# A graph-network kernel's x stage: PSUM banks re-shared, whole-chunk VectorE passes given a PSUM operand, squares moved to ScalarE

## The diff under test

In the x stage banks 0 and 1 are now shared by two tiles each (`xT_ps` with `h3_ps`, `h1_ps` with `m_ps`), with new waits on TensorE between them, and `dq_ps` moves to bank 5. The freed bank 4 holds the input of the scan (`in_ps`) and, after it, the mean and its sum (`corr_ps`); bank 7 holds copies of `rcnt` and `joint` and the reciprocal deviations. So the scan, the mean, the sum, the centring, the picking of the joint rows and both scalings each have one operand in PSUM. The squares of x1 are made by ScalarE in place of VectorE. y1 comes from the centred row times `rstd * dinv`, where it was the scaled row times `dinv`. The declarations of three semaphores and the arguments of the first two calls on ScalarE are left out below.

```diff
 
         bank = [ctx.enter_context(nc.psum_tensor(f"bank{i}", [P, 512], F32)) for i in range(8)]
         leT16_ps = bank[6][:, :].bitcast(F16)
-        xT_ps, h1_ps, h3_ps, m_ps, dq_ps = (bank[i] for i in (0, 1, 4, 5, 7))
+        xT_ps, h1_ps, h3_ps, m_ps, dq_ps = (bank[i] for i in (0, 1, 0, 1, 5))
         h2_ps = [bank[2], bank[3]]
         car_ps = bank[6]
-        m_end = [m_ps, dq_ps, m_ps]
+        m_end = [dq_ps, bank[6][:, 256:512], dq_ps]
+        in_ps = bank[4][:, 0:D * (C + 1)].rearrange("p (f t) -> p f t", t=C + 1)
+        corr_ps = bank[4][:, 0:C * D].rearrange("p (t f) -> p t f", f=D)
+        rcnt_ps = bank[7][:, 0:T]
+        pick_ps = bank[7][:, T:2 * T]
+        rstd_ps, rd_ps = (bank[7][:, 2 * T + k * C:2 * T + (k + 1) * C] for k in range(2))
         x1T_ps = [bank[0], bank[1]]
         hd_ps = [bank[2], bank[3]]
         ZT_ps = [bank[1], bank[3]]
...
 
             def turn_x(c, v, s, t0, pairs):
                 need(pe, a_xT, c * 2 + v)
+                need(pe, a_h3, c * 2 + (v if c is LAST else 0))
                 for q in range(pairs):
                     t = t0 + 2 * q
                     ins = pe.transpose(xT_ps[:, q * P:(q + 1) * P],
...
                 n = pairs[v] * P
                 need(pe, a_xT, c * 2 + v + 1)
                 need(pe, a_h1, c * 2 + v)
+                if v == 0:
+                    need(pe, v_m, c)
                 pe.matmul(h1_ps[:, 0:n], w1s[:, :], xT[:, 0:n], start=True, stop=True).then_inc(t_h1, 1)
 
             def mlp_2(c, v, pairs=PAIRS):
...
                 n = pairs[v] * P
                 need(pe, a_h2, c * 4 + 2 * v + 2)
                 need(pe, a_h3, c * 2 + v)
+                if v == 0 and pairs is PAIRS:
+                    need(pe, a_xT, c * 2 + 2)
                 for g in range(2):
                     ins = pe.matmul(h3_ps[:, 0:n], w3s[:, g, :], h2[:, g, 0:n], start=(g == 0), stop=(g == 1))
                 ins.then_inc(t_h3, 1)
...
             def mlp_4(c, v):
                 need(pe, a_h3, c * 2 + v + 1)
                 if v == 0:
-                    need(pe, v_m, c)
+                    need(pe, a_h1, c * 2 + 2)
                 for q in range(PAIRS[v]):
                     g = q + v * PAIRS[0]
                     ins = pe.matmul(m_ps[:, g * 2 * D:(g + 1) * 2 * D], h3[:, q * P:(q + 1) * P], w4s[:, :],
...
                 nc.scalar.copy(di_ring[:, s, :], dst_row[:, bass.ds(c * C, C)])
                 nc.scalar.copy(si_ring[:, s, :], src_row[:, bass.ds(c * C, C)]).then_inc(a_idx, 1)
 
-            def chunk_A(c, s, after=True, ahead=True):
+            def chunk_A(c, s, after=True, ahead=True, after_2=True):
                 look(c + 1, 0, 1 - s)
                 x_T(c, 0)
-                if after:
+                if after_2:
                     deviate(c - 2)
                 look(c + 1, 1, 1 - s)
                 relu_1(c, 0)
...
                 look(c + 1, 4, 1 - s)
                 spread_mask(c, 0)
                 relu_2(c, 1)
+                if after:
+                    square_x(c - 1)
                 look(c + 1, 5, 1 - s)
                 relu_3(c, 1)
                 look(c + 1, 6, 1 - s)
+
+            def square_x(c):
+
+                need(act, v_xc, c + 1)
+                need(act, v_ss, c)
+                act.sem_inc(a_begun)
+                nc.scalar.activation(corr[:, C:C2, :], X1[:, bass.ds(c * C, C), :], ACT.Square).then_inc(a_xsq, 1)
 
             def deviate(c):
 
...
                 x_T(LAST, j, ENDS)
                 if j == 0:
                     deviate(LAST - 2)
+                    square_x(LAST - 1)
                 keep_x_end(j)
                 relu_1(LAST, j, ENDS)
                 relu_2(LAST, j, ENDS)
...
             def scan(at, c, stage):
 
                 g = c + stage * 2 * LOOPS
-                at.link(dve.tensor_copy(sc_in[:, :, 0], sc_out[:, :, C]))
+                m, y = (mk_ps, sc_in[:, :, :]) if stage else (mk[:, :, :], in_ps)
+                at.link(dve.tensor_copy(y[:, :, 0], sc_out[:, :, C]))
                 need(dve, a_mk, g + 1)
                 if stage:
                     need(dve, a_S, g - 2 * LOOPS)
-                m = mk_ps if stage else mk
-                dve.tensor_tensor_scan(sc_out[:, :, :].rearrange("p f t -> p (f t)"),
-                                       m.rearrange("p f t -> p (f t)") if stage else
-                                       mk[:, :, :].rearrange("p f t -> p (f t)"),
-                                       sc_in[:, :, :].rearrange("p f t -> p (f t)"), 0.0, ALU.mult,
-                                       ALU.add).then_inc(v_scan, 1)
+                dve.tensor_tensor_scan(sc_out[:, :, :].rearrange("p f t -> p (f t)"), m.rearrange("p f t -> p (f t)"),
+                                       y.rearrange("p f t -> p (f t)"), 0.0, ALU.mult, ALU.add).then_inc(v_scan, 1)
                 need(dve, v_scan, g + 1)
 
             sums = sc_out[:, :, 1:C + 1].rearrange("p f t -> p t f")
...
             link(dve.tensor_reduce(tmp[:, 4:5], j_hits[:, :], AX, ALU.add))
             dve.memset(j_sums[:, :, :], 0.0)
 
+            link(dve.tensor_copy(rcnt_ps, rcnt[:, :]))
+            link(dve.tensor_copy(pick_ps, joint[:, :]))
             link(dve.memset(j_old[:, :], 0.0))
             dve.memset(j_row[:, :], 0.0)
             for k, a in enumerate((rcnt, dinv, ndinv2)):
...
             def sum_messages(c, at):
                 need(dve, t_m, c * 2 + 2)
                 need(dve, v_scan, c)
-                dve.tensor_tensor(sc_in[:, :, 1:C + 1],
+                dve.tensor_tensor(in_ps[:, :, 1:C + 1],
                                   m_ps[:, 0:C * D].rearrange("p (t f) -> p f t", f=D),
                                   b4r[:, :].rearrange("p (f o) -> p f o", o=1).broadcast_to([P, D, C]),
                                   ALU.add).then_inc(v_m, 1)
...
             def add_mean(c, at):
 
                 cols = bass.ds(c * C, C)
-                cr = corr[:, 0:C, :]
-                at.link(dve.tensor_tensor(cr, sums, over_f(rcnt[:, cols], C), ALU.mult))
+                at.link(dve.tensor_tensor(corr_ps, sums, over_f(rcnt_ps[:, cols], C), ALU.mult))
                 need(dve, a_xd, c + 1)
-                at.link(dve.tensor_tensor(cr, X1[:, cols, :], cr, ALU.add))
+                at.link(dve.tensor_tensor(corr_ps, X1[:, cols, :], corr_ps, ALU.add))
 
             def centre_x1(c, at):
-                cr = corr[:, 0:C, :]
-                at.link(dve.tensor_reduce(st[:, 0, 0:C], cr, AX, ALU.add))
-                at.link(dve.scalar_tensor_tensor(out=X1[:, bass.ds(c * C, C), :], in0=over_f(st[:, 0, 0:C], C),
-                                                 scalar=-1.0 / D, in1=cr, op0=ALU.mult, op1=ALU.add))
-
-            def square_x1(c, at):
+                at.link(dve.tensor_reduce(st[:, 0, 0:C], corr_ps, AX, ALU.add))
+                dve.scalar_tensor_tensor(out=X1[:, bass.ds(c * C, C), :], in0=over_f(st[:, 0, 0:C], C), scalar=-1.0 / D,
+                                         in1=corr_ps, op0=ALU.mult, op1=ALU.add).then_inc(v_xc, 1)
+                need(dve, v_xc, c + 1)
+
+            def sum_squares_x1(c):
+                need(dve, a_xsq, c + 1)
+                dve.tensor_reduce(rstd[:, bass.ds(c * C, C)], corr[:, C:C2, :], AX, ALU.add).then_inc(v_ss, 1)
+
+            def pick_old_row(c, at):
+
                 cols = bass.ds(c * C, C)
-                sq = corr[:, C:C2, :]
-                at.link(dve.tensor_tensor(sq, X1[:, cols, :], X1[:, cols, :], ALU.mult))
-                dve.tensor_reduce(rstd[:, cols], sq, AX, ALU.add).then_inc(v_ss, 1)
-
-            def pick_old_row(c, at):
-
-                cols = bass.ds(c * C, C)
-                at.link(dve.tensor_tensor(corr[:, 0:C, :], X1[:, cols, :], over_f(joint[:, cols], C), ALU.mult))
+                at.link(dve.tensor_tensor(corr[:, 0:C, :], X1[:, cols, :], over_f(pick_ps[:, cols], C), ALU.mult))
 
             def pick_old_sum(at):
 
...
 
                 cols = bass.ds(c * C, C)
                 need(dve, a_sd, c + 1)
-                at.link(dve.reciprocal(st[:, 6, 0:C], st[:, 6, 0:C]))
-                at.link(scaled(X1[:, cols, :], X1[:, cols, :], st[:, 6, :], C))
-                dve.tensor_tensor(T1[:, cols, :], X1[:, cols, :], over_f(dinv[:, cols], C),
-                                  ALU.mult).then_inc(v_y1, 1)
+                at.link(dve.reciprocal(rstd_ps, st[:, 6, 0:C]))
+                at.link(dve.tensor_tensor(rd_ps, rstd_ps, dinv[:, cols], ALU.mult))
+                scaled(T1[:, cols, :], X1[:, cols, :], rd_ps, C).then_inc(v_y1, 1)
+                need(dve, v_y1, c + 1)
+                at.done(scaled(X1[:, cols, :], X1[:, cols, :], rstd_ps, C))
 
             def look_A(c, u, s):
                 count(c, u)
...
                     centre_x1(c - 1, at)
                 look_A(c + 1, 3, 1 - s)
                 if after:
-                    square_x1(c - 1, at)
+                    pick_old_row(c - 1, at)
```

(18 more changed lines are left out.)

## What the kernel has to compute

```python
# layer 0: a four-layer MLP on every edge, averaged at the destination node
x_j = x[j_idx]; x_i = x[i_idx]
msg = jnp.concatenate([x_i, x_j - x_i], axis=-1)
h = relu(msg @ W1 + b1); h = relu(h @ W2 + b2); h = relu(h @ W3 + b3)   # 64 -> 64 -> 128 -> 64
m = h @ W4 + b4                                                         # -> 32
s = segment_sum(m, i_idx); cnt = segment_sum(ones, i_idx)
x = layernorm(x + s / maximum(cnt, 1.0))
# layer 1: Chebyshev convolution, K = 3
deg = segment_sum(edge_weight, dst)
dinv = where(deg > 0, rsqrt(maximum(deg, 1e-12)), 0.0)
w_hat = -dinv[dst] * edge_weight * dinv[src]
prop = lambda v: segment_sum(w_hat[:, None] * v[src], dst)
Tx1 = prop(x); Tx2 = 2.0 * prop(Tx1) - x
x = layernorm(x + relu(x @ W[0] + Tx1 @ W[1] + Tx2 @ W[2] + b))
```

## Baseline

| what | us |
|---|---|
| median of 3 runs | 1302.56 (1300.34 to 1308.96) |
| the profiled execution, its own time | 1307.98 |
| its span in the profile | 1306.2 |
| GpSimd (POOL) busy, 994 instructions | 953.3 (73%) |
| VectorE (DVE) busy, 1695 instructions | 744.5 (57%) |
| TensorE (PE) busy, 2415 instructions | 525.4 (40%) |
| ScalarE (ACT) busy, 580 instructions | 306.9 (23%) |
| chain that ended last: GpSimd on x_ring, line 492 | 23% |
| chain that ended last: GpSimd on y_ring, line 492 | 23% |
| chain that ended last: GpSimd on out_dram, line 573 | 12% |
| chain that ended last: "issue" | 23% |

### Profiler output for the unedited kernel

One profiled execution on the slowest core, in us unless ns is written; L12 is line 12 of the kernel. 1 busy time (PEld: TensorE's weight loads), 2 busy tenths in 40 slices (PEclk: granted clock), 3 DMA queues, 4 the chain that ended last, 5 costly groups with the idle time before them and its releaser, 6 DMA issues.

```text
span 1306.2 us, 11442 instructions
## 1 busy us (share of the span) xinstructions
PE 525.4 (40%) x2415; PEld 395.6 (30%) x2415; DVE 744.5 (57%) x1695; ACT 306.9 (23%) x580; POOL 953.3 (73%) x994
## 2 busy tenths in 40 slices
PE   1465554445555556233231312332220467455500
PEld 1243332223333233222221212222220466445500
DVE  6665444545544567777777766777665555433420
ACT  0142222222222222222222221222221222112100
POOL 6777777777777775477767775777777777777775
PEclk9997776777777776666656556666665555555555
DMA  1211111111111110122222221222211000000000
GB/s 30 52 14 20 13 20 20 20 20 20 20 20 20 20 20 22 48 85 87 87 86 80 87 57 46 74 73 73 73 44 43 14 12 12 11 11 11 11 11 8
DMA packets 44549, 48.88 MB, mean 37 GB/s; under 512 B 21097, under 2 KB 41200, under 8 KB 44528
## 3 DMA queue, kind: packets, MB, share of 16 engines
q0 software_dynamic: 31488, 15.74, 7.9%
q1 hardware_dynamic: 12880, 32.82, 7.0%
q10 hardware_dynamic: 160, 0.10, 0.0%
HBM read 26.52 MB, written 22.52 MB: 38 GB/s over the span
## 4 chain that ended last, share of the span: by engine, by line
POOL 59%; issue 23%; PE 5%; DMA 5%; DVE 5%; SPq 1%; ACT 1%; POOLq 0%; DVEq 0%; ACTq 0%
POOL x_ring L492 23%; POOL y_ring L492 23%; POOL out_dram L573 12%; DMA y_ring<-y_by_slot,si_ring 2%; PE bank L783 2%; DMA brow<-in_L_gnn_b_dram 2%; SPq L392 1%; PE bank L654 1%; DVE sc_in L1296 1%; PE bank L661 1%; PE bank L773 1%; DVE bank L1272 1%; DMA y_by_slot<-j_y,j_i 0%; DVE sc_out L1208 0%; PE bank L647 0%
## 5 line engine op out<-in xcount | busy, mean ns | idle before, releaser
L492 POOL DMA_INDIRECT y_ring<-y_by_slot,si_ring x392 | 370.1, 944 | 128.8 <-issue 126.4
L573 POOL DMA_INDIRECT out_dram<-o_ring,di_ring x196 | 192.6, 983 | 61.3 <-issue 60.4
L492 POOL DMA_INDIRECT x_ring<-in_x_dram,si_ring x196 | 193.2, 986 | 59.7 <-issue 59.4
L492 POOL DMA_INDIRECT x_ring<-in_x_dram,di_ring x196 | 191.9, 979 | 60.6 <-issue 60.3
L1195 DVE SCALAR_TENSOR_TENSOR hits<-bank,src,place 128x196 f32<-128x196 f32 x196 | 74.8, 419 | 209.7 <-PE bank L620 204.9
L737 PE MATMUL bank<-ident,x1d 128*128 128x128 f32 x196 | 43.4, 377 | 256.4 <-DVE x1d L1283 256.4
L737 PEld LDWEIGHTS bank<-ident,x1d 128*128 128x128 f32 x196 | 34.7, 200 | 259.8 <-issue 243.9
L783 PE MATMUL bank<-wf,ZT 128*128 128x32 f32 x392 | 87.9, 392 | 27.8 <-ACT ZT L1025 27.8
L783 PEld LDWEIGHTS bank<-wf,ZT 128*128 128x128 f32 x392 | 88.1, 332 | 33.3 <-ACT ZT L1025 33.3
L639 PE MATMUL bank<-ident,x_ring 128*128 128x128 f32 x98 | 26.8, 416 | 174.2 <-DMA x_ring<-in_x_dram,si_ring 165.0
L753 PEld LDWEIGHTS bank<-wd,x1T 128*128 128x128 f32 x392 | 79.9, 281 | 3.9
(11 more groups left out here) (264 smaller groups left out, 1278.5 us busy)
## 6 DMA issues: line engine op xcount, KB each, us to landing
xin<-in_x_dram SPq DMA_DIRECT2D x13, 960.0 KB
out_dram<-od SPq DMA_DIRECT2D x13, 960.0 KB
y_ring<-y_by_slot,si_ring POOLq DMA_INDIRECT x392
y_by_slot<-T SPq DMA_DIRECT2D x27, 224.0 KB, 2.0
x_ring<-in_x_dram,di_ring POOLq DMA_INDIRECT x196, 2.4
x_ring<-in_x_dram,si_ring POOLq DMA_INDIRECT x196, 2.4
out_dram<-o_ring,di_ring POOLq DMA_INDIRECT x196, 2.1
brow<-in_L_gnn_b_dram SPq DMA_DIRECT2D x1, 192.0 KB
```

What stands on the lines that cost most here:

```text
L492: nc.gpsimd.indirect_dma_start(out=ring, out_offset=None, in_=table, in_offset=bass.IndirectOffsetOnAxis(ap=idx[:, s, k:k + 1], axis=0)).t ...
L573: nc.gpsimd.indirect_dma_start(out=out[:, :], out_offset=bass.IndirectOffsetOnAxis(ap=di_ring[:, s, k:k + 1], axis=0), in_=o_ring[:, s, k, ...
```

## Measured

The edit saved 0.64% of the run time.

The changed kernel took 1295.58 us in the median of 8 runs (1294.49 to 1299.19), against 1306.92 us for the kernel before in 8 runs of its own; the ratio is 0.9936, with a 95% interval of 0.9916 to 0.9956. It is faster, by less than 1%, and the forecast of 1292 us (1286 to 1300) holds.

The account below looks back on a forecast made before the run. The prediction took GpSimd's gathers to bound the x stage. About 11 us of held gather time should go, with about 0.5 us taken off for the tail, giving 1292 us as likeliest, between 1286 and 1300.

Parts of the forecast that it names:

- VectorE holds a path to SBUF which the gather needs: x stage: whole-chunk passes with all operands in SBUF stretch a gather from 0.95 to 1.39 us; PSUM operands should end it.
- GpSimd bounds the stage, and only shorter gathers or the tail move the end: x stage: gathers follow 0.30 us apart, waiting only for issue; only shorter issue or the tail behind the last moves the end.
- 15.0 us for all gathers: Upper bound on the gain: excess over all 392 gathers, 385.1 - 370.1 us, some of it from the unchanged preparation.
- 11 us by the rate from 200 to 420 us: Expected gather gain: 5.8 us excess from 200 to 420 us, scaled to the passes from about 90 to 505 us.
- The moved squares and the single scaling shorten VectorE only: x stage: these two edits shorten only VectorE, which is off the chain there; no gain of their own was given.
- The new waits on TensorE add some 2 us to a chunk's MLP and are hidden: x stage: some 2 us more per chunk's MLP, hidden because it now waits several us for each half chunk.
- About 0.5 us off in the tail: After the last gather: the tail keeps its order, and about 0.5 us was taken off for it.
- The rival, shared banks that delay the MLP until GpSimd waits for its ring: x stage: ScalarE frees the ring late, GpSimd waits a few us in each of 13 chunks, near 1320 us; slower given 0.05.

## Afterwards

### Why the prediction was right

The main cause, shown: a VectorE pass that reads two operands, both from SBUF, makes a gather that begins inside the pass wait almost until the pass ends, and in the x stage GpSimd's gathers are the chain, with 0.30 us between them and nothing to wait for. The change gave each of those passes an operand in PSUM, and the gathers of x went from 385.1 to 372.2 us in total. With only these operands put back into SBUF the kernel took 1306.66 us, as long as before (ratio 0.9997, 0.9977 to 1.0016). An added pass of 2.15 us in each of 12 chunks took the changed kernel to 1.0045 of the kernel before with both operands in SBUF, and left it at 0.9932 with one in PSUM (0.9924 without the added pass). That VectorE holds a path to SBUF which the gather needs, as the forecast read it, fits all of this; the runs show where the operands must lie, not the path itself.

The Trainium skill, "SBUF — State Buffer", section "SBUF: two separate sides", says that VectorE and GpSimd share one pair of SBUF ports as an exclusive lock, which a VectorE op with two SBUF inputs takes against a GpSimd op that reads SBUF, and that the other side blocks. The trace agrees for this direction: the gathers have their indices in SBUF (`di_ring`, `si_ring`), and one that began 0.04 us into a pass of 2.15 us took 2.93 us in place of 0.94. The page has the lock for the whole instruction of whoever came first. No run here shows that for a gather: of the 12 added passes with both operands in SBUF five began 0.12 to 0.89 us into a gather, and all 12 took 2150 to 2154 ns, against 2148 with the PSUM operand. A gather lengthened a whole-chunk pass only where the two began within 0.05 us of each other, and then by at most 0.08 us (lines in the last section).

Point by point:

- *GpSimd bounds the stage, and only shorter gathers or the tail move the end.* Right. 25.8 us more of VectorE work that held no gather left the ratio at 0.9932, against 0.9924 for the changed kernel beside it.
- *Between two bounds: 15.0 us for all gathers, 11 us by the rate from 200 to 420 us.* Measured 12.9 us, between the two (10.5 us in a second execution of the changed kernel, where the gathers of x took 374.6 us). Laying the rows of both engines over each other (a gather's time less 0.943 us, put down to the pass in which it began) gives for the kernel before: scan 3.2 us in 11 gathers, centring 2.6 in 8, y1 2.1 in 7, squares 1.6 in 6, sum with X1 1.0 in 3, pick 0.9 in 6, scaling 0.6 in 2; 12.1 us in 43 gathers. After, none of these passes holds one. What is left of the upper bound, 2.2 us, is in the preparation and in the long centring of the other nodes' rows (1.4 us), which the change does not touch.
- *The moved squares and the single scaling shorten VectorE only.* A gap in the reasoning: by the list above the squares held gathers too, 1.6 us of them. The sum was by means of all gathers, so it had them in. With the squares on ScalarE but the other operands in SBUF, though, nothing was gained (ratio 0.9997). What one pass no longer holds, the others can: when gathers shift, they meet other passes. The mean pass held none before and 12 gathers, 2.2 us, in that run.
- *The new waits on TensorE add some 2 us to a chunk's MLP and are hidden.* Right: up to 2.5 us a chunk at the first product, with GpSimd's idle time unchanged at 120.3 us.
- *About 0.5 us off in the tail.* A judgement, which no run can resolve. The tail behind the gathers of the last chunk's first part took 37.0 us before and 39.0 us in the first profile after, but 36.9 us in a second execution of the same kernel. Nearly all of the difference is one product that takes 1.98 us at full clock and 3.78 us at 1.2 GHz; TensorE had waited for rows of x ahead of it, and its clock rose before that product in three of the six profiled executions and behind its start in the other three. No cost of the change shows there beyond that spread, though the three long ones all had the operands in PSUM. A gain of 12.9 us shows as 11.9 us between two profiles, part of it lost by that clock.
- *The rival, shared banks that delay the MLP until GpSimd waits for its ring (1320 us).* It did not happen: GpSimd's longest wait from 85 to 455 us was 0.3 us, all of it issue.

The forecast of 10.5 us less is a ratio of 0.992, inside the measured interval of 0.9916 to 0.9956, toward its fast end.

### What to carry to other kernels

Where GpSimd issues indirect DMAs back to back and is the chain, look at VectorE passes that read two operands, both in SBUF: a spread in the duration of equal gathers (0.94 to 1.39 us here) is the sign, and the surplus of their total over undisturbed ones is the most that can be won. Give all such passes an operand in PSUM rather than moving one of them to another engine: with the squares moved, the order changed and the rest left in SBUF the time was that of before. A few microseconds in a serial tail of products can come from the clock of one execution, so compare two executions of the same kernel before a change is blamed for them.

### What the runs showed of the hardware beyond that

A reduction with one input in SBUF does not hold a gather, not even one of 2.13 us, while a two-operand pass of the same rows does. Timeline of the changed kernel near 490 us:

```profile
489.25 2.13 DVE L1294 TENSOR_REDUCE st<-xin 128x60 f32<-128x1920 f32 x1
489.54 0.94 POOL L500 DMA_INDIRECT x_ring<-in_x_dram,si_ring  x1 [0.30 <-issue]
490.79 0.94 POOL L500 DMA_INDIRECT x_ring<-in_x_dram,di_ring  x1 [0.30 <-issue]
491.42 2.16 DVE L1297 SCALAR_TENSOR_TENSOR x1d<-st,xin 128x1920 f32<-128x1920 f32 x1
492.04 2.36 POOL L500 DMA_INDIRECT x_ring<-in_x_dram,si_ring  x1 [0.30 <-DMA x_ring<-in_x_dram,si_ring]
```

Two gathers begin inside the reduction and take 0.94 us; the one that begins inside the centring takes 1.42 us longer, which is the rest of that pass (493.58 - 492.04 = 1.54 us) less 0.12. The same 0.12 us is missing at the added pass (206.27 - 204.16 = 2.11 us left of it, 1.99 us held), and 0.18 us at the scan shown with the operands back in SBUF (0.47 us left, 0.29 us held). Whether the gather needs the path only that long after it begins, or the pass lets it go that long before its recorded end, no run here separates. A pass that began 0.12 us or more into a gather ran beside it, as the added passes did.

When the two begin almost together, VectorE can be the one that waits. Timeline of the kernel before near 189 us:

```profile
189.46 0.67 DVE L1386 SCALAR_TENSOR_TENSOR X<-st,corr 128x448 f32 x1
189.47 0.94 POOL L492 DMA_INDIRECT x_ring<-in_x_dram,di_ring  x1 [0.30 <-issue]
```

This centring took 0.67 us, where most others took 0.62 or 0.63, and the gather its 0.94 us. The kernel before has four such passes of 0.66 to 0.67 us, the kernel with the operands back in SBUF four of 0.67 to 0.70 us, the changed kernel none.
